# Residual adds of chunks 0 to 2: from one VectorE add out of PSUM to a ScalarE copy and a GpSimd add

## The edit

The two residual adds of chunks 0 to 2 leave VectorE. For `proj`, ScalarE copies the bank to `y`, and GpSimd adds `x_sb` to it in SBUF. For each half of `down`, ScalarE copies the bank to a new SBUF tile `more`, and GpSimd adds that to `y`. The bank now counts as emptied when ScalarE has copied it. A new semaphore, `residual_added`, holds VectorE's layer-norm statistics until GpSimd has added. The plan and its numbers stay as they are, and so does the end code for chunk 3.

```diff
@@ -177,10 +177,10 @@
     for it in scores:
         if it[1:4] not in blocks:
             blocks.append(it[1:4])
-    by_act = [it for it in slotted if it[0] in ("xT", "v", "wo", "ffnw", "onT", "x1T", "gate", "up")
+    by_act = [it for it in slotted if it[0] in ("xT", "v", "wo", "ffnw", "onT", "proj", "x1T", "gate", "up", "down")
               or (it[0] in ("q", "k", "q turned", "k turned") and it[1] > 0) or (it[0] == "stack" and it[1:] != (1, 0))]
     by_dve = [("weights",), ("q", 0), ("q turned", 0), ("k", 0), ("k turned", 0), ("stack", 1, 0)]
-    by_dve += [it for it in slotted if it[0] in ("oT", "proj", "down")]
+    by_dve += [it for it in slotted if it[0] == "oT"]
 
     with ExitStack() as ctx:
         def sb(name, shape, dt=F32):
@@ -221,6 +221,7 @@
         o_rows = sb("o_rows", [P, CT, P])
         o_n = sb("o_n", [P, C])
         y = sb("y", [P, 2, CT, P])
+        more = sb("more", [P, CT, P])
         x1T = sb("x1T", [P, C])
         st6 = sb("st6", [P, CT, 6])
         mv = sb("mv", [P, CT, 2])
@@ -285,6 +286,7 @@
         dve_chain = sem("dve_chain")
         pool_chain = sem("pool_chain")
         stats_ready = sem("stats_ready")
+        residual_added = sem("residual_added")
         rstd_ready = sem("rstd_ready")
         rows_normalised = [sem("rows_normalised0"), sem("rows_normalised1")]
         hidden_ready = sem("hidden_ready")
@@ -542,6 +544,18 @@
                         last = nc.gpsimd.tensor_scalar(y[:, e % 2, t], y[:, e % 2, t], mv[:, t, 0:1], rstd[:, t:t + 1],
                                                        ALU.subtract, ALU.mult)
                     last.then_inc(rows_normalised[1], 1)
+                elif kind == "proj":
+                    e = it[1]
+                    pool.wait_ge(act_emptied, number(by_act, it))
+                    pool.wait_ge(x_loaded[e], 16)
+                    nc.gpsimd.tensor_tensor(y[:, e % 2], y[:, e % 2], x_sb[:, e * CT:(e + 1) * CT],
+                                            ALU.add).then_inc(residual_added, 1)
+                elif kind == "down":
+                    e, part = it[1:]
+                    rows = slice(part * CT // DOWNS, (part + 1) * CT // DOWNS)
+                    pool.wait_ge(act_emptied, number(by_act, it))
+                    nc.gpsimd.tensor_tensor(y[:, e % 2, rows], y[:, e % 2, rows], more[:, rows],
+                                            ALU.add).then_inc(residual_added, 1)
                 elif kind == "gate":
                     m = (3 * it[1] + it[2]) % 2
                     pool.wait_ge(act_emptied, number(by_act, it))
@@ -636,6 +650,19 @@
                     if k >= 2:
                         wait_product(act, ("oT", k // 2 - 1, k % 2))
                     nc.scalar.activation(o_sb[:, k % 2], o_acc[:], ACT.Copy).then_inc(o_copied, 1)
+                elif kind == "proj":
+                    e = it[1]
+                    if e >= 2:
+                        act.wait_ge(out_written[e % 2], 16 * (e // 2))
+                    nc.scalar.activation(y[:, e % 2].rearrange("p t d -> p (t d)"), home(it)[:],
+                                         ACT.Copy).then_inc(act_emptied, 1)
+                elif kind == "down":
+                    e, part = it[1:]
+                    if e:
+                        act.wait_ge(residual_added, (DOWNS + 1) * (e - 1) + 2 + part)
+                    rows = slice(part * CT // DOWNS, (part + 1) * CT // DOWNS)
+                    nc.scalar.activation(more[:, rows].rearrange("p t d -> p (t d)"), home(it)[:, 0:C // DOWNS],
+                                         ACT.Copy).then_inc(act_emptied, 1)
                 elif kind == "onT":
                     e = it[1]
                     if e:
@@ -790,23 +817,9 @@
                             mine[:, :, g:g + 1].rearrange("p (t j) o -> p t j o", j=4)
                             .to_broadcast([P, CT, 4, DH]), ALU.mult)
                     last.then_inc(dve_emptied, 1)
-                elif kind == "down":
-                    e, part = it[1:]
-                    wait_product(dve, it)
-                    rows = y[:, e % 2, part * CT // DOWNS:(part + 1) * CT // DOWNS].rearrange("p t d -> p (t d)")
-                    nc.vector.tensor_tensor(rows, home(it)[:, 0:C // DOWNS], rows, ALU.add).then_inc(dve_emptied, 1)
-                elif kind == "proj":
-                    e = it[1]
-                    wait_product(dve, it)
-                    rows = y[:, e % 2].rearrange("p t d -> p (t d)")
-                    dve.wait_ge(x_loaded[e], 16)
-                    if e >= 2:
-                        dve.wait_ge(out_written[e % 2], 16 * (e // 2))
-                    inputs = x_sb[:, e * CT:(e + 1) * CT, :].rearrange("p t d -> p (t d)")
-                    nc.vector.tensor_tensor(rows, home(it)[:], inputs, ALU.add).then_inc(dve_emptied, 1)
                 elif kind == "stats":
                     e, which = it[1], it[2]
-                    dve.wait_ge(dve_emptied, number(by_dve, (("proj", e), ("down", e, DOWNS - 1))[which]))
+                    dve.wait_ge(residual_added, (DOWNS + 1) * e + (1, DOWNS + 1)[which])
                     if e or which:
                         dve.wait_ge(rows_normalised[1 - which], e + which)
                     for t in range(CT):
```

## The computation

```python
QKV = x @ qkv.T                       # q and k are then turned by RoPE
scores = einsum('bhsd,bhtd->bhst', q, k) / sqrt(8)
scores = scores * tril(ones)
scores = where(scores == 0.0, -inf, scores)
attn = softmax(scores)
a = einsum('bhst,bhtd->bhsd', attn, v).reshape(B, S, D) @ wo.T
x = layernorm(x + a)                  # residual 1: "proj"
h = silu(x @ wg.T) * (x @ wu.T)       # weights are int32 times 1/127
x = layernorm(x + h @ wd.T)           # residual 2: "down"
```

## Baseline

| what | before |
|---|---|
| median of three runs | 253.43 us (252.05 to 255.67) |
| profiled execution, its own time | 254.39 us |
| its span in the trace | 252.7 us |
| TensorE matmul busy | 229.5 us (91%) |
| VectorE busy | 214.5 us (85%) |
| ScalarE busy | 195.9 us (78%) |
| GpSimd busy | 95.6 us (38%) |
| chain that ended last | PE 46%, DVE 34%, ACT 11%, issue 6%, POOL 2% |

### One profiled run, no edit

One profiled execution on the slowest core, in us unless ns is written; L12 is line 12 of the kernel. 1 busy time (PEld: TensorE's weight loads), 2 busy tenths in 40 slices (PEclk: granted clock), 3 DMA queues, 4 the chain that ended last, 5 costly groups with the idle time before them and its releaser, 6 DMA issues.

```text
span 252.7 us, 4963 instructions
## 1 busy us (share of the span) xinstructions
PE 229.5 (91%) x1691; PEld 105.2 (42%) x1691; DVE 214.5 (85%) x436; ACT 195.9 (78%) x400; POOL 95.6 (38%) x110
## 2 busy tenths in 40 slices
PE   8899999999899999999997989999997999973781
PEld 3254455424433325424445443346432334532571
DVE  1357898989998988889999988999999799995575
ACT  2169999999899998799994899995798998851220
POOL 8927910264063255079700202551620635007102
PEclk9999999999979999999999999999999999999797
DMA  6935556403013500002745022000010000001001
GB/s 191 276 111 180 178 182 189 164 3 83 3 39 130 166 3 0 3 3 49 235 169 174 0 89 82 0 3 0 0 47 0 0 3 0 3 1 42 0 4 42
DMA packets 13626, 17.96 MB, mean 71 GB/s; under 512 B 928, under 2 KB 6432, under 8 KB 13600
## 3 DMA queue, kind: packets, MB, share of 16 engines
q1 hardware_dynamic: 13072, 17.37, 22.1%
q10 hardware_dynamic: 528, 0.26, 0.3%
HBM read 10.29 MB, written 7.34 MB: 70 GB/s over the span
## 4 chain that ended last, share of the span: by engine, by line
PE 46%; DVE 34%; ACT 11%; issue 6%; POOL 2%; POOLq 0%; ACTq 0%; DVEq 0%
PE slot L930 25%; DVE p_sb L775 25%; PE o_acc L930 14%; ACT p_sb L630 7%; PE side L930 3%; DVE st L813 2%; POOL y L542 1%; ACT y L648 1%; DVE y L806 1%; DVE mv L816 1%; ACT v_square L609 1%; POOL rstd L562 1%; DVE st L709 1%; PE slot L955 1%; DVE p_sb L753 1%
## 5 line engine op out<-in xcount | busy, mean ns | idle before, releaser
L775 DVE SCALAR_TENSOR_TENSOR p_sb<-slot,p_sb 128x512 f32<-128x512 f32 x244 | 152.1, 682 | 12.4 <-ACT p_sb L630 12.0
L630 ACT ACTIVATE p_sb<-slot 128x512 f32<-128x512 f32 x244 | 131.3, 622 | 10.3 <-PE slot L930 9.5
L930 PE MATMUL o_acc<-p_sb,vs 128*32 128x512 f32 (+3 forms) x768 | 77.5, 499 | 1.6 <-DVE p_sb L775 1.3
L930 PE MATMUL slot<-qs,ks 32*128 32x512 f32 (+3 forms) x328 | 57.0, 410 | 2.8 <-DVE p_sb L775 1.5
L930 PEld LDWEIGHTS slot<-qs,ks 32*128 32x128 f32 x328 | 27.3, 183 | 44.4 <-issue 30.1
L775 DVE SCALAR_TENSOR_TENSOR p_sb<-side,p_sb 128x512 f32<-128x512 f32 x44 | 30.0, 682 | 2.5 <-ACT p_sb L630 2.5
L630 ACT ACTIVATE p_sb<-side 128x512 f32<-128x512 f32 x44 | 27.4, 624 | 3.0 <-PE side L930 1.5
L930 PEld LDWEIGHTS o_acc<-p_sb,vs 128*32 128x32 f32 x768 | 17.7, 108 | 24.4 <-issue 17.4
L930 PE MATMUL side<-qs,ks 32*128 32x512 f32 (+3 forms) x56 | 21.9, 424 | 0.8 <-DVE p_sb L775 0.7
L930 PE MATMUL slot<-x1T,ffT 128*128 128x512 f32 (+1 forms) x44 | 21.1, 587 | 0.0
L548 POOL TENSOR_SCALAR eg<-eg 128x512 f32<-128x512 f32 x9 | 5.6, 620 | 39.7 <-ACT gu L661 39.6
(11 more groups left out here) (129 smaller groups left out, 243.2 us busy)
## 6 DMA issues: line engine op xcount, KB each, us to landing
k_terms_dram<-parts SPq DMA_DIRECT2D x16, 256.0 KB
qs<-q_terms_dram SPq DMA_DIRECT2D x14, 256.0 KB, 4.0
ks<-k_terms_dram SPq DMA_DIRECT2D x14, 256.0 KB, 3.7
q_terms_dram<-parts SPq DMA_DIRECT2D x8, 256.0 KB
x_sb<-in_L_attn_x_dram SPq DMA_DIRECT2D x3, 256.0 KB, 6.8
out_dram<-y SPq DMA_DIRECT2D x3, 256.0 KB, 2.3
cos_sb<-in_cos_dram SPq DMA_DIRECT2D x2, 256.0 KB, 4.8
sin_sb<-in_sin_dram SPq DMA_DIRECT2D x2, 256.0 KB, 5.4
```

The source lines that it names most:

```text
L630: nc.scalar.activation(p_sb[:, u % NP], home(it), ACT.Exp, scale=SCORE_SCALE).then_inc(exp_done, 1)
L775: nc.vector.scalar_tensor_tensor(out=e, in0=home(it), scalar=0.0, in1=e, op0=ALU.not_equal, op1=ALU.mult).then_inc(zeros_masked, 1)
L930: return nc.tensor.matmul(o, lhsT, rhs, start=start, stop=stop, **kw)
```

## Measured

New time over old: 1.017, so slower.

The changed kernel took 257.44 us (median of 4 runs, 256.12 to 258.75), the kernel before 253.16 us beside it. The ratio is 1.017 with a 95% interval of 1.0117 to 1.0224, so it is slower by about 4.3 us, or 1.7%.

A forecast was written before the change was run, and what follows sets the result against it. No one engine was taken to bound the kernel, with TensorE, ScalarE and VectorE all busy; 1.3 + 1.3 + 0.9 - 2.35 = +1.15 us, plus 0.6 us for ScalarE, gave 255.2 us, range 252.3 to 258.2.

The forecast's parts named there:

- The waits and their net price: Before the statistics of chunks 0 and 1: VectorE idles about 2.0, 2.0, 1.7 us, costing 1.3, 1.3, 0.9 us more.
- 2.35 us given back where scores stand between add and statistics: Chunk 2 and chunk 0's down halves: scores lie in between, so the removed adds give VectorE 2.35 us back.
- The 0.6 us for ScalarE: Added for ScalarE's 4.2 us of copies, most of which was said to fall into VectorE's own stalls.
- The way to a faster kernel: Seven banks and queued exponentials absorb the three stalls: about 251 us; chance of faster by over 2% 0.03.

## Looking back

### Why the prediction was right in direction and short in size

The forecast was 255.2 us in a range of 252.3 to 258.2; 257.44 us was measured, against 253.16 us before. So the loss is 4.3 us where 1.8 us was forecast. The main cause is that VectorE stands idle in front of the layer-norm statistics until ScalarE has copied and GpSimd has added: 2.06, 2.32 and 1.50 us at the three places where the plan puts the statistics directly behind the product. When the statistics were taken over rows that were ready, with all copies and adds still made, the time was 254.71 us instead of 257.44 us (those rows were the rows of x, and everything else was kept), the same as before within its interval (ratio 1.0016, 0.9974 to 1.0059). With the wait alone put into the kernel before, and nothing given to ScalarE, it took 259.97 us (ratio 1.0301). With only the projection's residual moved, which has two of the three waits, it took 257.12 us (ratio 1.0119); with only the down product's moved, which has one, 254.52 us (1.0056).

Delays below are those against the kernel before, in one trace of each kernel, counted from an early copy of `o_acc` ahead of everything that was changed. The kernel before reached that copy 1.62 us later than the changed one (50.19 against 48.57 us), so the delays add up to 5.5 us and not to 4.3 us.

- **The waits and their net price: right.** Forecast were idle times of 2.0, 2.0 and 1.7 us, with a net delay of 1.3, 1.3 and 0.9 us once the vanished adds are set off. The traces show 2.06, 2.32 and 1.50 us, and VectorE reached the statistics 1.32, 1.26 and 0.78 us later. Their sum is 3.4 us, against a measured difference of 4.3 us. The parts came from durations of the kernel before: a copy of 0.62 us (it took 0.60), an add of 1.28 us (1.285). The add of half that size was taken as half, 0.64 us, and took 0.73 us.
- **2.35 us given back where scores stand between add and statistics: wrong, and the larger of the misses.** From 79.87 to 126.38 us the changed kernel lost two VectorE adds of 0.42 us and its delay went from 2.71 to 2.70 us; from 197.49 us on it lost two more and the delay went from 5.57 to 5.52 us. Only the 0.69 us add of chunk 2's projection, with five masks between it and the statistics, gave back 0.22 us. So about 0.3 us came back of 2.35 us; with 0.3 in its place the forecast's own sum would give 257.2 us. That it would come so close is partly luck, as the sum has no term for the clock and has 0.6 us for ScalarE that no run shows. With all nine adds left out, and no copy or add in their place, the kernel took 252.57 us against 253.24 us. So 4.6 us of VectorE's time were worth 0.7 us (interval of the ratio 0.9934 to 1.0015). Its trace shows where they count. It gained 0.47, 0.51 and 0.58 us up to the first scalings of chunks 0, 1 and 2, where adds had stood close in front of the statistics, and nothing from 78.78 to 140.81 us; about 1.6 and 0.45 us were lost again at TensorE's lower clock. VectorE's 85% of busy time did not make it the engine that sets the pace there; TensorE's matmuls were busy for 29.88 of the 30 us from 90 to 120 us. The sum charged the stalls in full, which was right, and credited the removals elsewhere in full, which was not.
- **TensorE's clock: left out of the sum.** In the profiled execution the granted clock fell to the lower level, 1.2 GHz, for longer than before: 0.51 over 75 to 78 us where the kernel before had 0.93, and 0.66 over 193 to 196 us where it had 1.00. Each cost about 1.1 us of delay (1.61 to 2.71 us, 4.52 to 5.57 us). Just before the second, TensorE had waited 1.3 us for ScalarE's scaling, but it did so in the kernel before too, at a full clock. In one trace each, the falls do not go with the waits. The first cost 0.96 us with the statistics over x and 1.6 us with no adds, where VectorE waits for nothing, and nothing with the wait alone or with the projection's residual alone, which have the waits. The second cost at least 1.15 us with the statistics over x and 0.45 us with no adds. What brings them is open. In the changed kernel's trace the clock is about 2.4 us of the 5.5 us of delay (0.29, 1.10 and 1.05 us); how much of the 4.3 us between the medians it is, no run shows. The waits don't need the clock either, since the changed kernel's runs at 0.974 and 0.979 took 256.1 and 256.4 us while the kernel before at 0.976 to 0.987 took 251.9 to 254.5 us.
- **The 0.6 us for ScalarE: right in kind, small in effect while the waits are there.** ScalarE did lose its order at chunk 0. It stood 1.26 us for the projection and made the check of v afterwards. VectorE's own wait hides that. It shows once the wait is gone: with the statistics over x, VectorE stood 0.54 us for ScalarE's exponentials and took up its masks 0.45 us later than in the kernel before, counted from the same early copy of `o_acc`. Chunk 0's scaling came 0.87 us later there, part of it at the lower clock (0.56 over 69 to 72 us), and with no adds at all 0.47 us earlier.
- **The way to a faster kernel, banks and queued exponentials absorbing the stalls: did not happen.** Each stall delayed the statistics whole, less the add that it replaced and, at chunk 1's first statistics, less the 0.33 us that VectorE had waited there before. Only 0.22 us of the third came back, by chunk 2's first statistics.

On the length of the add, the Trainium skill, "GPSIMD Engine Reference", section "Engine selection", advises against elementwise adds of two inputs on GpSimd as about twice as slow as on VectorE. This trace agrees: 1285 ns against 689 ns for 128x512 and 733 ns against 417 ns for 128x256. That alone would have been harmless, since GpSimd has the time; it costs because an engine waits at the end of it: with the same adds made and nobody waiting, the kernel took 254.71 us.

What stays open is the split between waits and added work. By the medians, 2.7 us go with the waits (257.44 to 254.71 us) and 2.1 us with the copies and adds (254.71 to 252.57 us), of which 0.7 us is set off by what left VectorE. By the ratios it is 3.9, 1.1 and 0.7 us. Each interval is over a microsecond to either side, and both ways have the waits as the larger part.

### What to carry to other kernels

Before moving an operation off a busy engine, look at what that engine does next in its own order: if it is the consumer, the engine exchanges 0.7 us of work for 2 us of waiting, and the busy share falls while the time rises. Credit the removed work only in stretches where that engine's wait ends last; here 4.6 us removed at no cost moved the end by 0.7 us, less than its interval. And a consumer can't simply be moved back to hide the wait, because it has consumers too: moving the statistics 4 to 9 scores later gave 265.36 us, with ScalarE waiting 7.0 us, TensorE 6.4 us, and a mean granted clock of 0.93.

### What the runs showed of the hardware that was not expected

In the kernel that still made every copy and add but took the statistics over the rows of x (254.71 us), VectorE's statistics overlap GpSimd's two-input add for the first time. Its timeline at chunk 1 has, of GpSimd and then of VectorE:

```profile
138.90 1.28 POOL L552 TENSOR_TENSOR y<-y,x_sb 128x512 f32<-128x512 f32 x1 [14.06 <-ACT y L658]
```

```profile
139.12 1.09 DVE L833 TENSOR_SCALAR ve<-mv 128x4 f32<-128x4 f32 x1
140.12 0.68 DVE L804 SCALAR_TENSOR_TENSOR p_sb<-slot,p_sb 128x512 f32<-128x512 f32 x1
```

The small VectorE operation on 128x4 takes 170 ns in the kernel before. Here it lasted 1.09 us, and ended at 140.21 us, when GpSimd's add did (140.18 us). At chunk 0 the same happened: 0.82 us, ended at 66.26 us, the add at 66.24 us. So that run was not free of waiting: 1.6 us of it had turned into a wait that the list of waits doesn't show, since it is counted as busy time. It may be a part of what separates that run from the one with all nine adds left out (252.57 us); their traces also differ in the mean granted clock, 0.954 against 0.974. The masks, which read one operand from PSUM and one from SBUF, kept their mean of 682 ns in both kernels with GpSimd busy 8 us longer. The Trainium skill, "GPSIMD Engine Reference", section "Specifications", says that GpSimd shares its SBUF interfaces with VectorE and that instructions of VectorE in a two-port mode or with two SBUF inputs contend with it. The trace agrees that some VectorE operations are held and others not; which mode the held one runs in, no run here shows.
